# GNN kernel, one core: three VectorE operands held in PSUM, four products per PSUM bank, and address, window and index loads moved ahead of waits

## The edit

Three PSUM regions hold operands that VectorE read from SBUF: the counting row (copied once before the layers and once before the scores), the score vector (copied once before the scores) and the exponentials of a turn (a ScalarE copy each turn). In the layers four products go to one bank instead of one. In the layers and the last stage `lower_ap` works out the window's address ahead of the waits. In the last stage the windows are loaded between the comparisons, the copy of `rel` stands ahead of the wait for the look-up, an addition waits for four products at a time, and ScalarE issues the load of low index bits four groups ahead instead of two, from the middle of `prepare`.

```diff
         den_ps = ps[4][:, 0:HI]
+        iota_ps = ps[7][:, 0:P]
+        a_ps = ps[6][:, 0:PW]
+        exp_ps = ps[5][:, 0:TPI]
...
             def exponentials(i):
                 act.wait_ge(masked, i + 1)
-                act.activation(exp_now[:, :], masked_s[:, :], ACT.Exp).then_inc(exp_ready, 1)
-                act.wait_ge(exp_ready, i + 1)
+                act.activation(exp_now[:, :], masked_s[:, :], ACT.Exp).then_inc(exp_made, 1)
+                act.wait_ge(exp_made, i + 1)
+                act.activation(exp_ps, exp_now[:, :], ACT.Copy).then_inc(exp_ready, 1)
                 act.activation(exp_both[:, 1, ds(i * TPI, TPI)], exp_now[:, :], ACT.Copy, scale=-1.0)
                 act.activation(exp_t[:, ds(i * TPI, TPI)], exp_now[:, :], ACT.Copy).then_inc(exp_kept, 1)
...
             def prepare(turn, h, more):
                 group = 2 * turn + h
-                if more:
-                    act.wait_ge(lo_hot_ready, LO_HOTS * (group + 1))
-                    load_lo(h, group + 2)
                 act.wait_ge(weight_ready, group + 1)
                 def distance(n):
...
                     distance(n)
                     if n >= 1:
                         weigh(n - 1)
+                    if more and n == 2:
+                        act.wait_ge(lo_hot_ready, LO_HOTS * (group + 3))
+                        load_lo(h, group + 4)
                 weigh(len(HOT_ACT) - 1)
             act.sem_inc(hot_act, 2 * len(HOT_ACT))
             act.sem_inc(hot_pool, 2 * len(HOT_POOL))
             for s in range(2):
                 load_lo(s, s)
-            with act.Fori(0, TURNS - 1) as i:
+            for s in range(2):
+                act.wait_ge(lo_hot_ready, LO_HOTS * (s + 1))
+                load_lo(s, s + 2)
+            with act.Fori(0, TURNS - 2) as i:
                 for h in range(2):
                     prepare(i, h, True)
+            for h in range(2):
+                prepare(TURNS - 2, h, False)
             for h in range(2):
                 prepare(TURNS - 1, h, False)
...
                             pe.wait_ge(added[q * QUAD + QUAD - 1], no * GROUPS + 2 * i + t // HALF + 1)
                             pe.wait_ge(hot_ready, no * 2 * GROUPS + i * QUADS + t // QUAD + 1)
                         pe.wait_ge(row_in[t], gathers(no, i))
-                        ins = pe.matmul(ps[t % HALF][:, 0:D], hot[:, t % HALF, :], row_of(t, D), start=True, stop=True)
+                        ins = pe.matmul(ps[q][:, (t % QUAD) * D:(t % QUAD + 1) * D], hot[:, t % HALF, :], row_of(t, D), start=True, stop=True)
                         if t % QUAD == QUAD - 1:
                             ins.then_inc(rows_used, QUAD)
                 pe.wait_ge(added[HALF - 1], (no + 1) * GROUPS + 1)
...
                 first = group * HALF + q * QUAD
                 dve.tensor_tensor(hot[:, q * QUAD:(q + 1) * QUAD, :],
-                                  iota_f[:, :].rearrange("p (o n) -> p o n", o=1).to_broadcast([P, QUAD, P]),
+                                  iota_ps.rearrange("p (o n) -> p o n", o=1).to_broadcast([P, QUAD, P]),
                                   rel_t[:, ds(first, QUAD)].rearrange("p (t o) -> p t o", o=1).to_broadcast([P, QUAD, P]),
                                   ALU.is_equal).then_inc(hot_ready, 1)
+            def sums_of(window):
+                to = agg[:, ds(window * D, D)]
+                dve.lower_ap(to)
+                return to
             def add_tile(t, window, sums, summed):
+                to = sums_of(window)
                 if summed:
                     dve.wait_ge(rows_used, USED + LAYER_B * T + t + summed)
                 dve.wait_ge(bank_free, HALF + t)
-                to = agg[:, ds(window * D, D)]
                 dve.tensor_tensor(to, to, sums, ALU.add).then_inc(bank_free, 1)
             def add_quad(l, group, q, windows):
-                dve.wait_ge(rows_used, USED + l * T + group * HALF + (q + 1) * QUAD)
                 for j in range(q * QUAD, (q + 1) * QUAD):
+                    to = sums_of(windows[j])
+                    if j % QUAD == 0:
+                        dve.wait_ge(rows_used, USED + l * T + group * HALF + (q + 1) * QUAD)
                     if j:
                         dve.wait_ge(added[j - 1], l * GROUPS + group + 2)
                     else:
                         dve.wait_ge(added[HALF - 1], l * GROUPS + group + 1)
-                    to = agg[:, ds(windows[j] * D, D)]
-                    dve.tensor_tensor(to, to, ps[j][:, 0:D], ALU.add).then_inc(added[j], 1)
+                    dve.tensor_tensor(to, to, ps[q][:, (j % QUAD) * D:(j % QUAD + 1) * D], ALU.add).then_inc(added[j], 1)
             def layer_sums(l):
                 dve.wait_ge(rows_used, USED + l * T)
...
                 dve.wait_ge(agg_set, (stage_no + 1) * BLOCKS)
             dve.wait_ge(w21_taken, LAYERS - 1)
+            own.add(dve.tensor_copy(iota_ps, iota_f[:, :]))
+            own.wait()
             layer_sums(0)
             table_rows(0)
...
                 return col.rearrange("p (t o) -> p t o", o=1).to_broadcast([P, QUAD, n])
             def iotas(n):
-                return iota_f[:, 0:n].rearrange("p (o n) -> p o n", o=1).to_broadcast([P, QUAD, n])
+                return iota_ps[:, 0:n].rearrange("p (o n) -> p o n", o=1).to_broadcast([P, QUAD, n])
             def den_quad(i, q):
...
                 own.add(dve.tensor_tensor(den_hot[:, at, 0, 0:HI], iotas(HI), wide(hilo[:, 0, here], HI), ALU.is_equal))
                 dve.tensor_tensor(den_hot[:, at, 1, :], iotas(P), wide(hilo[:, 1, here], P), ALU.is_equal)
                 own.wait()
-                dve.tensor_tensor(den_hot[:, at, 0, 0:HI], den_hot[:, at, 0, 0:HI], wide(exp_now[:, here], HI),
+                dve.tensor_tensor(den_hot[:, at, 0, 0:HI], den_hot[:, at, 0, 0:HI], wide(exp_ps[:, here], HI),
                                   ALU.mult).then_inc(den_hot_ready, 1)
             def scores(i, k):
                 dve.wait_ge(pos_ready, BANKS + i * PAIRS + 2 * k + 2)
                 at = slice((k % 2) * 2, (k % 2) * 2 + 2)
                 of = pos[:, at, :, :].rearrange("p s k d -> p (s k) d")
-                own.add(dve.tensor_tensor(of, of, a_08[:, :].rearrange("p (o d) -> p o d", o=1).to_broadcast([P, QUAD, PW]), ALU.mult))
+                own.add(dve.tensor_tensor(of, of, a_ps.rearrange("p (o d) -> p o d", o=1).to_broadcast([P, QUAD, PW]), ALU.mult))
                 own.wait()
                 dve.tensor_reduce(score[:, k * QUAD:(k + 1) * QUAD], of, axis=AX, op=ALU.add).then_inc(score_ready, 1)
...
             dve.wait_ge(q_taken, BLOCKS)
             dve.wait_ge(x1_kept, BLOCKS)
+            own.add(dve.tensor_copy(iota_ps, iota_f[:, :]))
+            own.add(dve.tensor_copy(a_ps, a_08[:, :]))
+            own.wait()
             hot_pairs(0, 0)
             hot_pairs(0, 1)
             with dve.Fori(0, TURNS - 1) as i:
...
             dve.wait_ge(hi_ready, 1)
             dve.wait_ge(exp_kept, TURNS + 1)
-            def hot_lo(s, group, lap):
+            def hot_lo(s, group, lap, added_next=None):
                 dve.wait_ge(lo_in[s], 16 * (lap + 1))
-                for e0, e1 in ((0, QUAD * P), (QUAD * P, LOOKS * P)):
+                windows = []
+                for q in range(LO_HOTS):
+                    e0, e1 = q * QUAD * P, (q + 1) * QUAD * P
                     dve.tensor_scalar(lo_hot[:, s, e0:e1], lo_row[:, s, e0:e1], node_c[:, 0:1], None,
                                       ALU.is_equal).then_inc(lo_hot_ready, 1)
+                    if added_next is not None:
+                        windows += load_windows(added_next * HALF + q * QUAD, DVE_E, QUAD)
+                return windows
             def weights_of(s, group, lap, more):
+                here = slice(s * HALF, (s + 1) * HALF)
+                dve.wait_ge(hot_act, len(HOT_ACT) * (group + 1))
+                dve.wait_ge(hot_pool, len(HOT_POOL) * (group + 1))
+                dve.tensor_copy(rel_2[:, :, here], rel_both[:, :, ds(group * HALF, HALF)])
                 dve.wait_ge(looked_up, group + 1)
                 for j in LOOKED:
                     of = ps[4 + 2 * s + j // QUAD][:, (j % QUAD) * HI:(j % QUAD + 1) * HI]
                     ins = dve.scalar_tensor_tensor(chosen[:, j, :], iota_f[:, 0:HI], hi_t[:, ds(group * HALF + j, 1)], of,
                                                    ALU.is_equal, ALU.mult, accum_out=rden_e[:, s * HALF + j:s * HALF + j + 1])
                 own.add(ins)
+                given = exp_both[:, :, ds(TPI + group * HALF, HALF)]
+                dve.lower_ap(given)
                 own.wait()
-                dve.wait_ge(hot_act, len(HOT_ACT) * (group + 1))
-                dve.wait_ge(hot_pool, len(HOT_POOL) * (group + 1))
-                here = slice(s * HALF, (s + 1) * HALF)
-                dve.tensor_copy(rel_2[:, :, here], rel_both[:, :, ds(group * HALF, HALF)])
```

(23 more changed lines are left out.)

## What the kernel has to compute

```python
def gin(h, W1, b1, W2, b2, eps):             # three layers
    for l in range(3):
        agg = segment_sum(h[src], dst, n)
        z = (1.0 + eps[l]) * h + agg
        h = maximum(z @ W1[l] + b1[l], 0.0) @ W2[l] + b2[l]
    return h
def attention(h, w, a):
    hi, hj = h[src], h[dst]
    e = leaky_relu(concatenate([hi, hj], -1) @ w, 0.2) @ a
    exp_e = exp(e)
    denom = segment_sum(exp_e, src, n)
    return segment_sum(hi * exp_e / denom[src], dst, n)
x = layernorm(x + gin(x, ...))
x = layernorm(x + attention(x, ...))
```

## Where the time went without the edit

| | |
|---|---|
| median of 3 runs | 12332.99 us |
| profiled execution, its own time | 12382.28 us |
| its span | 12380.5 us |
| PE / PEld busy | 6636.8 / 5188.6 us (54% / 42%) |
| DVE / ACT busy | 5016.7 / 1323.1 us (41% / 11%) |
| POOL busy | 7282.3 us (59%) |
| second layer, 2850 to 5200 us | 1547 POOL operations, POOL busy 1487.84 us, DVE 670.17 us, granted clock 0.50 |
| scores, 8100 to 10000 us | POOL busy 1133.12 us, DVE 1013.51 us, granted clock 0.74 |
| last stage, 10450 to 12300 us | DVE busy 1268.18 us, PE 1249.61 us, POOL 890.39 us, granted clock 0.76 |

### Its profile

The page is one execution under the profiler, slowest core; times in us unless marked ns, Lnnn a source line. Parts: engine busy times, 40 slices in busy tenths (PEclk is TensorE's granted clock), DMA queues, the critical chain, the costliest instruction groups (busy, mean ns, idle before and its releaser), DMA issues.

```text
span 12380.5 us, 139844 instructions
## 1 busy us (share of the span) xinstructions
PE 6636.8 (54%) x29613; PEld 5188.6 (42%) x29614; DVE 5016.7 (41%) x16299; ACT 1323.1 (11%) x4061; POOL 7282.3 (59%) x7578
## 2 busy tenths in 40 slices
PE   3444444454444444544444444665565656566765
PEld 2333333343333333333333333555555555566665
DVE  2222222232222222322222222555555555577777
ACT  0000000010000000000000000211111211134445
POOL 5666666656666666566666666565555655544443
PEclk7555555555555555555555555777777777777777
DMA  2111111121111111211111111454454544433333
GB/s 73 43 44 43 43 44 43 43 56 43 44 43 44 43 44 43 53 50 44 43 44 43 44 44 43 120 139 127 129 131 132 138 132 128 127 110 112 112 112 111
DMA packets 935452, 929.28 MB, mean 75 GB/s; under 512 B 254994, under 2 KB 745243, under 8 KB 935382
## 3 DMA queue, kind: packets, MB, share of 16 engines
q0 software_dynamic: 240448, 548.24, 17.0%
q1 hardware_dynamic: 629540, 264.34, 7.8%
q10 hardware_dynamic: 65426, 116.27, 3.4%
HBM read 782.72 MB, written 143.75 MB: 75 GB/s over the span
## 4 chain that ended last, share of the span: by engine, by line
another core or an unknown queue 40%; issue 20%; DVE 10%; PE 10%; POOL 8%; DMA 6%; DVEq 2%; SPq 2%; ACT 1%; ACTq 0%; POOLq 0%
POOL rows L612 8%; PE psum L999 3%; DVE agg L1210 3%; DMA idx_now<-src_t 2%; DMA rows<-table_g,idx_now 2%; DVE big L1428 2%; PE psum L916 2%; PE psum L1017 2%; PE psum L1014 2%; DMA rows<-in_x,idx_now 1%; DVE agg L1221 1%; DVE work L1326 1%; SPq L463 1%; PE psum L1047 1%
## 5 line engine op out<-in xcount | busy, mean ns | idle before, releaser
L916 PE MATMUL psum<-rows,hot 128*128 128x128 f32 x9984 | 3645.8, 484 | 3970.0 <-DVE hot L1199 1982.8
L916 PEld LDWEIGHTS psum<-rows,hot 128*128 128x128 f32 x9984 | 2442.5, 313 | 5173.1 <-DVE hot L1199 1906.3
L612 POOL DMA_INDIRECT rows<-table_g,idx_now x3328 | 3201.1, 962 | 1981.7 <-DMA idx_now<-src_t 1003.7
L1221 DVE TENSOR_TENSOR agg<-agg,psum 128x128 f32 x4992 | 1430.8, 287 | 5421.8 <-remote 3086.5
L612 POOL DMA_INDIRECT rows<-table_p,idx_now x1664 | 1722.8, 1035 | 1189.8 <-SPq L497 700.6
L612 POOL DMA_INDIRECT rows<-in_x,idx_now x1664 | 1608.7, 967 | 928.6 <-issue 500.9
L999 PE MATMUL psum<-work 128*128 128x98 f32 x3360 | 671.8, 365 | 921.4 <-DVE work L1326 507.2
L654 POOL TENSOR_SCALAR hot<-iota_f,big 128x128 f32<-128x128 f32 x832 | 677.7, 825 | 804.7 <-DVE big L1437 804.7
L999 PEld LDWEIGHTS psum<-work 128*128 128x128 f32 x3360 | 609.8, 272 | 984.9 <-DVE work L1326 546.7
L1047 PE MATMUL psum<-rows,hot 128*128 128x128 f32 x3328 | 721.7, 379 | 446.8 <-DVE agg L1210 401.6
L1014 PE MATMUL psum<-big,work 128*128 x3328 | 860.4, 346 | 160.0 <-DVE work L1350 109.0
(11 more groups left out here) (149 smaller groups left out, 4081.0 us busy)
## 6 DMA issues: line engine op xcount, KB each, us to landing
x_of<-rows SPq DMA_DIRECT2D x416, 256.0 KB
rows<-x_of SPq DMA_DIRECT2D x416, 256.0 KB, 3.1
rows<-table_g,idx_now POOLq DMA_INDIRECT x3328
work<-rel_rows ACTq DMA_DIRECT2D x208, 256.0 KB
big<-lo_rows ACTq DMA_DIRECT2D x208, 256.0 KB, 3.5
rows<-in_x,idx_now POOLq DMA_INDIRECT x1664
rows<-table_p,idx_now POOLq DMA_INDIRECT x1664
idx_now<-src_t SPq DMA_DIRECT2D x832, 4.0 KB
```

Of the source, the lines that this page charges most:

```text
L612: pool.indirect_dma_start(out=slots[:, j, 0:wide], out_offset=None, in_=table, in_offset=bass.IndirectOffsetOnAxis(ap=idx_now[:, j:j + 1], ...
L916: ins = pe.matmul(ps[t % HALF][:, 0:D], hot[:, t % HALF, :], row_of(t, D), start=True, stop=True)
L1221: dve.tensor_tensor(to, to, ps[j][:, 0:D], ALU.add).then_inc(added[j], 1)
```

## Measured

Change in run time: +0.83%.

The changed kernel is slower. It takes 12418.11 us (12 runs, 12355.99 to 12462.39) against 12296.54 us for the kernel before (12 runs, 12266.77 to 12381.75), a ratio of 1.0083 (95% interval 1.0057 to 1.0108). The profiled execution spans 12429.9 us against 12380.5 us. The profiled execution of the kernel before is 86 us above the median of its kernel, that of the changed kernel 14 us, so the two traces show only 49 us of the 122 us between the medians.

The account below looks back on a forecast made before the run. GpSimd's gathers were taken to fill most of the layers and, with slot release, pace the scores; VectorE bounds the last stage. Gains of 60 + 70 + 145 = 275 us off 12333 gave 12070 us predicted, range 11850 to 12320.

Parts of the forecast that it names:

- The last stage was to give 145 us: Last stage, VectorE's own chain: 0.8 us a group, less what TensorE then holds back, 0.7 x 208 = 145 us.
- the two terms of its size: Last stage, per group: 0.4 us from idle times of 0.34, 0.29 and 0.42 us, and 0.05 us on each of eight adds.
- TensorE held nothing back: Last stage: the 0.8 us a group was counted as 0.7 us, for what TensorE would then hold back.
- The operations were not to get shorter: VectorE's one-hot comparison and score products: with one operand in PSUM the operation itself should not get shorter.
- The strongest way to a slower time: PSUM reads lengthen VectorE operations by 0.1 us, nothing recovered at GpSimd: about 12500 us; slower by over 1%: 0.05.
- The gathers were to get shorter: GpSimd gathers beside VectorE operations may shorten: 0.94 us undisturbed, 1.38 us for one beside them; means 962 and 1035 ns.
- The step that failed: GpSimd: of 100 us busy time in the layers and 150 us in the scores, 60 and 70 us counted as gain.
- VectorE's stall of 13 us in the layers: Layers: a VectorE stall of 13.11 us, releaser unnamed by the profile, behind which GpSimd idles; claimed not touched.
- Four products in a bank: Layers: four products per bank keep two quads in flight as before, so given nothing.
- The extra ScalarE copy: Scores: copying 16 exponentials costs about 0.2 us a turn, mostly hidden.
- The sum itself: Whole kernel: 60 + 70 + 145 = 275 us off 12333 us, with 12070 us predicted.

## Afterwards

### Why the prediction was wrong

The main cause: the operands that VectorE reads from PSUM made the score stage longer, from 2900 to 3115 us, and that took back more than the 183 us that the last stage had won. On another chip the stage took 2577 us with all operands in SBUF and 2900 us with the counting row and the score vector in PSUM. How this comes about is shown in the layers: with the operand in PSUM, VectorE no longer holds GpSimd up, the gathers run in an unbroken stream, and TensorE's counts reach the waiting engines late in it, 11.6 us in a stall of the layers that was there before the change, and 14.5 us in one of the changed scores. On the chip where the changed score stage takes 2937 us the kernel is 2.4% slower (ratio 1.0244, 1.0210 to 1.0277), and not 0.8%.

What is shown of this and what is argued. With the score stage's operands alone put back into SBUF the kernel took 0.9897 of the time before (0.9876 to 0.9918), and that stage 2577 us. With ScalarE's copy of the exponentials kept beside that it took 2595 us, so the copy is not the cost. With only the counting row in PSUM, on another chip, the stage took 2983 us, where it took 2937 us with all three in PSUM, so this one operand is enough for the loss; the score vector alone was not run. That the unbroken stream does it, and not the read from PSUM as such, is shown in the layers. There, on one chip, the row back in SBUF shortened the three layers from 7538 to 7368 us, and clearing a scratch tile on GpSimd behind every fourth gather, with the row still in PSUM, shortened them from 7538 to 7423 us, which is 115 of those 170 us. For the scores, where the loss is largest, the same is argued from that and was not run. Counts are the later there the longer the stage takes (on average 2.4 us late at 2577 us, 3.4 us at 2937 us and 4.0 us at 3115 us), but the stream is not all of it: with the counting row alone in PSUM 268 gathers took over 1.0 us, more than the 113 with all three there, and the stage was 46 us longer. What holds TensorE's counts back inside the chip stays open.

Point by point:

- The last stage was to give 145 us. It gave 183 us, and 185 us when it was the only change. The mechanism was right, and the two terms of its size missed in opposite ways, so that the number came near by luck. Eight additions got 0.75 us shorter and not 0.4 us, some 0.64 us of it by the address worked out ahead of the wait. The idle times gave 0.13 us a group and not 0.4 us, because the window loads made the comparisons around them longer (0.93 us for two and not 0.62 us). TensorE held nothing back: VectorE waited 0.9 us in all for its products at the additions.
- The operations were not to get shorter by an operand in PSUM, and did not, beyond 6 ns (689 to 683 ns). The strongest way to a slower time, operations that get longer by 0.1 us, did not happen either. The kernel got slower another way.
- The gathers were to get shorter with an operand of the operations beside them in PSUM, and did: 962 to 943 ns and 1035 to 966 ns.
- The Trainium skill, in "SBUF — State Buffer", SBUF: two separate sides, calls the port pair that VectorE and GpSimd share an exclusive lock, which a VectorE operation with two SBUF inputs takes as well, but only against a GpSimd operation that reads SBUF. The trace agrees for these gathers, whose indices lie in SBUF: the longest gather of layers 2 and 3 is 1463 ns with both operands in SBUF and 961 ns with one in PSUM, and all 149 over 1.0 us ran beside a comparison with two SBUF operands.
- The step that failed: that half of the gathers' shortening would come back as time, 60 us in the layers and 70 us in the scores. The layers got 21 us longer and the scores 215 us. GpSimd's busy time fell by 62 us in layers 2 and 3 while its idle time rose by 72 us. The shorter gathers were followed by longer pauses: they were not what the ring of gather, comparison, product and addition waited for.
- With it fell the statement that VectorE's stall of 13 us in the layers is not touched. The stall was in the rows, with a releaser that the profile did not name, and it was taken for a constant. It is a late count of TensorE: it ends 11.6 us after the product it waits for. In the layers its counts come late or in time by how the gathers run, and the change acted on just that. In the scores the idle time with that releaser before VectorE's comparison grew from 774 to 1050 us.
- Four products in a bank were given nothing. Together with the address ahead of the wait they won 34 to 49 us a layer once the counting row was back in SBUF, read across two chips of which one was 42 us faster as a whole, so it may be a third less; which of the two did is not told apart.
- The extra ScalarE copy was to be mostly hidden, and is: with it alone kept, the score stage took 2595 us, without it 2577 us.
- The sum itself, 12333 less 275 us, gives 12058 us where 12070 us was forecast, and the 12333 us of three runs were 12297 us in twelve. Neither matters beside the miss.

### What to carry to other kernels

A stall whose releaser the profile does not name is not a constant: find which count the waiting engine waits for and when its producer ended, before a change near it is priced. Freeing an engine from a contention pays only if the ring waits for that engine; compare its busy plus idle time per stage, not its busy time. Address work for a dynamic slice belongs ahead of the wait: here four dependent additions went from 1.57 to 1.25 us by it.

### What the runs showed of the hardware

- While GpSimd streams indirect gathers at 1.25 us each, TensorE's semaphore counts come in time for the first six nearly always, mostly for the first ten (3 to 25 of some 62 were late there), and then late, 14.5 us in the turn shown, mostly until the stream ends; with no gathers running they came within 0.1 us. A clear of 0.33 us behind every fourth gather moved the onset: 12 of 56 products late at gather 13, not 58 of 61.
- One and the same program took 12297 us on one chip and 11928 to 11970 us on others. In the traces both kinds of stage with gathers differ: the old score stage took 2900 us on the first chip and 2585 us on another, the three old layers 7593 and 7489 us, the profiled execution on the first chip being 86 us above its median.
- Two semaphore instructions behind a gather left GpSimd's pitch at 1.26 us in the scores. A clear of a 128x256 tile took 0.33 us and moved the next gather from 1.25 to 1.43 us behind.
